# Key order set by ACT's writes, a new order of the engines' work, and output chains of four heads in an attention block with a routed linear layer

## The diff under test

Keys: within each of the first four tiles, exponentials of rows 0 to 3 and values are written by ACT in the order in which the moved tiles come out, so that the scores of rows 4 to 7 read K in runs of 32 neighbours; the last group's tiles are moved as well. The exponentials of rows 0 to 3 get a buffer of their own (`early`). Output: two chains of four heads for each group (the last group keeps chains of two), with three context buffers instead of four. The mask gets a buffer of its own and is taken right ahead of the first row maximum. The planner's constants are replaced, and the tables' and the mask's DMA issues are placed by it too.

```diff
-WARMING = {("turn_x", 0): 16, ("turn_x", 2): 8, ("turn_x", 4): 5, ("turn_x", 6): 3}
+WARMING = {("turn_x", 0): 16, **{("turn_x", t): 2 for t in range(1, NT)}}
...
 def moved_tiles(u):
-    return MOVED if u + 1 < NKV else 0
+    return MOVED
 def late_rows(u):
-    return range(4, NT) if u + 1 < NKV else range(NT - 1, 3, -1)
+    return range(4, NT)
-WHEN = {"turn_x": (-2.178, -2.067), "lora": (-2.59, 0.227), ...
+WHEN = {"turn_x": (-3.251, -2.566), "lora": (-2.804, 0.411), ...
+def first_head(u, h):
+    return 0 if u + 1 < NKV else h // 2 * 2
+def last_head(u, h):
+    return REP - 1 if u + 1 < NKV else h // 2 * 2 + 1
+def output_steps(u):
+    if u + 1 < NKV:
+        return [("output", u, n, h) for h in range(REP) for n in range(2)]
+    return [("output", u, n, h) for hs in ((0, 2), (1, 3)) for h in hs for n in range(2)]
...
-TAKES = {"low": 0.62, "stats": 1.7, "root": 0.3, ...
-LANDS = {"move": 2.6, "sums": 2.6, "load": 3.2, "store": 4.4, "x_own": 4.0}
-WAKES = {"PE": 0.235, "ACT": 0.18, "DVE": 0.15, "POOL": 0.12, "SP": 0.07}
+TAKES = {"stats": (1.67, 1.75), "root": (0.1, 0.2), ...
+WAKES = {"PE": 0.045, "ACT": 0.024, "DVE": 0.06, "POOL": 0.1, "SP": 0.017}
+ISSUES = {"move": 2.55, "sums": 2.55, "k": 0.6, ...
+ALONE = {"move": 4.1, "sums": 4.05, "k": 3.2, ...
+QUEUED = {"move": 1.3, "sums": 1.1, "k": 1.25, ...
...
         # exps, on ACT
-                nc.scalar.activation(probs[:, at], probs[:, at], ACT.Exp, bias=negmax[:, i:i + 1], scale=-1.0,
+                row, to = probs[:, at], probs[:, at]
+                if i < 4:
+                    row = row.rearrange("p (t b k) -> p t b k", t=i + 1, b=4)
+                    to = early[:, at].rearrange("p (t k b) -> p t b k", t=i + 1, b=4)
+                nc.scalar.activation(to, row, ACT.Exp, bias=negmax[:, i:i + 1], scale=-1.0,
                                      accum_out=sums[:, i:i + 1]).then_inc(exp_done, 1)
         # value_copy, on ACT
-                nc.scalar.activation(V_turned[:, c, :], place(step), ACT.Copy, scale=scale_v[:, KT - 1, u:u + 1]).then_inc(values_copied, 1)
+                to, ps = V_turned[:, c, :], place(step)
+                if c == 0:
+                    to, ps = to.rearrange("p (t k b) -> p t k b", t=4, b=4), ps.rearrange("p (t b k) -> p t k b", t=4, b=4)
+                nc.scalar.activation(to, ps, ACT.Copy, scale=scale_v[:, KT - 1, u:u + 1]).then_inc(values_copied, 1)
         # scores, on PE
                         if i >= 4 and lo == 0 and moved_tiles(u):
-                            keys = [ap.rearrange("p (j k b) -> p b j k", j=MOVED, b=4) for ap in keys]
+                            keys = [ap.rearrange("p (j b k) -> p b j k", j=MOVED, b=4) for ap in keys]
         # output, on PE
-                if e == 0:
+                if first:
                     take_ring(step)
                 else:
-                    need = rescaled_at["output", u, p, n, 0]
+                    need = rescaled_at["output", u, n, h - 1]
...
         # mask_rows, on DVE
-                own(nc.vector.tensor_copy(mask_row[:, TOKENS - P:TOKENS], rope_b[:, 0:P]))
+                own(nc.vector.tensor_copy(mask_row[:, TOKENS - P:TOKENS], mask_sb[:, :]))
         # row_max, on DVE
             def row_max(u, i):
+                if (u, i) == first_max:
+                    mask_rows()
         # the order of DVE
                     row_stats(*of)
-                    if of[0] == GROUPS - 1:
-                        mask_rows()
```

More of the change, by code:

```diff
@@ L92, in tensor_classes @@
         put("V", [("values", u, 1, j) for j in value_tiles(u, 1)], *when("values1"))
-        chains = [(p, n, e) for p in range(2) for e in range(2) for n in range(2)] if u + 1 < NKV else LAST_CHAINS
-        put("O", [("output", u, *x) for x in chains], *when("output"))
+        put("O", output_steps(u), *when("output"))
     put("N", [("finish", n) for n in range(2)], *WHEN["finish"])
@@ L112, in seconds @@
     if kind == "scores":
-        return 3 * sum(max(0.109, 0.4435e-3 * n) for n in (min(step[2] + 1, 4) * P, (step[2] - 3) * P) if n > 0)
+        return (0.28, 0.352, 0.526, 0.7, 0.98, 1.06, 1.24, 1.4)[step[2]]
     if kind == "values":
-        return 3 * max(0.109, 0.4435e-3 * (HALF - max(0, step[3] - 4 * step[2]) * P))
+        return (0.7, 0.527, 0.352, 0.282)[max(0, step[3] - 4 * step[2])]
     if kind == "turn":
-        return 0.11 * (4 - max(0, step[3] - 4 * step[2]))
-    return {"project": 0.455, "output": 0.455, "lora_a": 1.31, "base": 3.5, "turn_v": 0.44, "turn_hidden": 0.22}.get(kind, 0.44)
@@ L127 @@
-WAKES = {"PE": 0.235, "ACT": 0.18, "DVE": 0.15, "POOL": 0.12, "SP": 0.07}
-STALLED = 0.09
-TURNED = ("turn", "turn_v", "turn_x", "turn_hidden")
[L130 to L135, removed]
+        return 0.109 * (4 - max(0, step[3] - 4 * step[2]))
@@ new lines, in seconds @@
+    if kind == "project":
+        return 0.476 if step[2] == "q" else 0.463
+    return {"output": 0.478, "lora_a": 1.35, "base": 3.57, "turn_hidden": 0.22}.get(kind, 0.44)
+TAKES = {"stats": (1.67, 1.75), "root": (0.1, 0.2), "invert": (0.08, 0.16), "scale": (1.42, 1.46), "normalise": (0.71, 0.81), "inverse": (0.42, 0.52),
+         "add": (0.79, 0.88), "linear": (0.79, 0.88), "row": (0.6, 0.69), "most": (2.1, 2.19), "floor": (2.0, 2.1), "scale_inverse": (2.05, 2.14), "ratios": (1.05, 1.1),
+         "norm": (0.6, 0.7), "logits": (0.9, 1.0), "route_exp": (0.15, 0.25), "routing": (6.7, 6.85), "gather": (1.92, 2.02), "lora_read": (0.2, 0.3),
+         "context": (0.52, 0.63), "vt": (0.57, 0.75), "sum": (1.36, 1.29), "split": (1.93, 2.0), "context_low": (1.24, 1.29), "square": (0.63, 0.72),
+         "moved": (0.52, 0.63), "moved_low": (1.21, 1.29)}
@@ new lines @@
+RESCALES = {"k": (0.57, 0.68), "v": (0.57, 0.67), "q": (0.71, 0.82), "output": (0.72, 0.82)}
+TERMS = {"k": (2.3, 2.28), "q": (2.66, 2.67)}
+WEIGHT, LINEAR = (0.7, 0.63), (1.96, 2.0)
+WAKES = {"PE": 0.045, "ACT": 0.024, "DVE": 0.06, "POOL": 0.1, "SP": 0.017}
+STALLED, DRAINS = 0.082, 0.17
+ISSUES = {"move": 2.55, "sums": 2.55, "k": 0.6, "v": 0.6, "q": 0.55, "o": 0.55, "a": 0.6, "b": 0.4, "x_own": 0.6, "store": 0.4, "tables": 3.0, "mask": 1.3}
+ALONE = {"move": 4.1, "sums": 4.05, "k": 3.2, "v": 3.0, "q": 2.9, "o": 2.85, "a": 3.5, "b": 2.8, "x_own": 3.7, "store": 2.2, "tables": 5.5, "mask": 3.0}
@@ new lines @@
+QUEUED = {"move": 1.3, "sums": 1.1, "k": 1.25, "v": 1.2, "q": 0.9, "o": 0.85, "a": 1.6, "b": 0.75, "x_own": 1.8, "store": 0.3, "tables": 3.6, "mask": 0.4}
+X_LANDS = (6.6, 8.7, 10.4, 12.1)
+TURNED = ("turn", "turn_v", "turn_x", "turn_hidden")
+AHEAD, SPARE = 23.85, 0
+SLACK = {"square": 8.89, "moved": 56.48, "moved_low": 20.34, "ratios": 1.43, "stats": -1.65, "scale": 92.84, "normalise": 49.37,
+         "gather": -4.26, "logits": -47.57, "routing": 31.5, "lora_read": -112.15, "high": -24.18, "low": 23.66, "max": 5.76,
+         "exp": 2.05, "inverse": -8.57, "norm": 36.8, "rescale": 7.99, "terms": 1.95, "sum": -22.02, "split": -93.62, "read": 22.05,
+         "vt": -63.09, "turn_v": -22.47, "context": -16.34, "context_low": -23.88, "weight": 2.36, "first_weight": 64.09}
@@ L138, in chain @@
 def chain(step):
-    return step[:4] if step[0] in ("project", "output") else step
+    if step[0] == "output":
+        return *step[:3], first_head(step[1], step[3])
+    return step[:4] if step[0] == "project" else step
 def emptied(step):
@@ L242, in awaited @@
         if kind == "routing":
-            return [("route_exp",)]
+            return [("route_exp",), ("mask",)]
         if kind == "linear":
@@ L247, in awaited @@
             u, i = at
-            return [("scores", u, i)] + ([("inverse", u - 1, i // 4)] + ([("move", u - 1, i)] if i >= 4 else []) if u else [("normalise", NT - 1)])
+            return [("scores", u, i), ("mask",)] + ([("inverse", u - 1, i // 4)] + ([("move", u - 1, i)] if i >= 4 else []) if u else [("normalise", NT - 1)])
         if kind == "exp":
@@ L284, in awaited @@
         if kind == "add":
-            return [("output", *at, 1)]
+            u, n, h = at
+            return [("output", u, n, last_head(u, h))]
         if kind == "row":
@@ L300, in awaited @@
             return [("weight", *weights[n - LANDING])] if n >= LANDING else []
+        if kind == "tables":
+            return [("load", *weights[LANDING - 1])]
+        if kind == "mask":
+            return [("tables",)]
         if kind == "sums":
@@ L332, in wanted @@
         if kind in ("add", "linear", "row"):
-            return at_us[{"add": ("output", *at, 1), "linear": ("base", *at), "row": ("finish", *at)}[kind]] - SLACK["read"]
+            return at_us[{"add": ("output", *at[:2], last_head(at[0], at[-1])), "linear": ("base", *at), "row": ("finish", *at)}[kind]] - SLACK["read"]
         if kind == "vt":
@@ L376, in plan @@
                     "sums": [("sums", *r) for r in halves],
-                    "load": [("load", *uw) for uw in weights], "x_own": [("x_own",)], "store": [("store", n) for n in range(2)]}
```

(83 more changed lines are left out.)

89 lines of the change are left out of this document (49 added, 40 removed).

## The computation

```python
xn = layernorm(x)                                  # x: 2 x 1024 x 512
q = dequant_matmul(xn, qw_q, scales_q)             # 32 heads of 128; one scale for 128 inputs and an output
k = dequant_matmul(xn, qw_k, scales_k)             # 8 heads of keys, each for 4 heads of queries
v = dequant_matmul(xn, qw_v, scales_v)
q, k = rope(q), rope(k)
attn = softmax(causal(q @ k.T / sqrt(128)))
ctx = attn @ v                                     # 1024 x (32 * 128)
att = dequant_matmul(ctx, qw_o, scales_o)          # one scale for each head (128 inputs) and output
h = (xn @ A.T) * combine(top2(softmax(xn @ W_router.T)))
out = x + att + (xn @ W_base.T + b_base + 2 * h @ B)
```

## The kernel as it stood

| | |
|---|---|
| time, median of 3 (lowest, highest) | 346.99 us (346.63, 347.16) |
| the profiled execution: its time; its span on the slowest core | 349.16 us; 347.4 us |
| granted TensorE clock, mean over the cores' spans | 0.970 to 0.978 |
| PE busy in 0 to 20 us, 20 to 35 us | 7.21 us, 12.23 us |
| PE busy in 35 to 80, 80 to 120, 120 to 160 us | 41.90, 37.76, 37.47 us |
| PE busy in 160 to 200, 200 to 240, 240 to 280 us | 38.59, 39.29, 39.74 us |
| PE busy in 280 to 310, 310 to 330, 330 to 347.4 us | 28.79, 18.97, 10.14 us |
| longest single wait of PE | 11.2 us, for the first normalised rows |

### Its profile

How to read it: one execution, slowest core, us unless ns; L and a number is a source line. 1 busy time by engine, 2 the same in 40 slices (tenths; PEclk the granted TensorE clock), 3 DMA queues, 4 the chain that set the end, 5 groups by cost and what they waited for, 6 DMA issues and landing times.

```text
span 347.4 us, 5505 instructions; the slowest of 8 cores (342.4 to 347.4 us)
## 1 busy us (share of the span) xinstructions
PE 312.1 (90%) x1742; PEld 246.3 (71%) x1742; DVE 252.3 (73%) x570; ACT 252.0 (73%) x556; POOL 225.4 (65%) x268
## 2 busy tenths in 40 slices
PE   5096899999899989998999999999999999898974
PEld 2065769765866779687967896788677878697953
DVE  3814798796949477787867896688668966977655
ACT  1179973749967678699749975998779776977732
POOL 2469867948783769558845996498829990793400
PEclk9679999999999989999999999999999999999999
DMA  7957650346715703562425542563255223343101
GB/s 198 267 175 149 165 113 2 87 107 149 164 46 115 182 2 112 153 161 62 122 63 151 151 123 68 146 153 108 67 144 167 87 77 93 74 122 98 32 0 62
DMA packets 47342, 39.23 MB, mean 113 GB/s; under 512 B 4560, under 2 KB 36944, under 8 KB 47312
## 3 DMA queue, kind: packets, MB, share of 16 engines
q1 hardware_dynamic: 47168, 38.70, 42.6%
q10 hardware_dynamic: 144, 0.17, 0.4%
HBM read 26.79 MB, written 0.52 MB: 79 GB/s over the span
## 4 chain that ended last, share of the span: by engine, by line
PE 53%; ACT 14%; DVE 9%; SPq 8%; DMA 6%; POOL 4%; issue 4%; ACTq 0%; DVEq 0%; POOLq 0%
PE ring L1378 20%; PE O_ps L1378 10%; PE ring L1383 10%; PE ring L1384 8%; SPq L763 4%; ACT ring L1050 4%; ACT ring L1055 4%; DMA rope_b<-in_mask 3%; PE ring L1535 3%; ACT probs L1010 3%; DMA moved<-probs 2%; SPq L739 2%; ACT PT_high L950 2%; PE ring L1505 1%; DVE Y L1320 1%
## 5 line engine op out<-in xcount | busy, mean ns | idle before, releaser
L1383 PE MATMUL ring<-xnT_high,W 128*128 128x256 f32 (+1 forms) x256 | 89.5, 366 | 10.2 <-ACT ring L1050 3.3
L849 POOL TENSOR_SCALAR W<-landed 128x512 fp32r<-128x512 int32 x80 | 49.5, 618 | 51.4 <-PE ring L1384 43.7
L1384 PE MATMUL ring<-xnT_low,W 128*128 128x256 f32 (+1 forms) x256 | 82.8, 338 | 0.0
L1055 ACT ACTIVATE ring<-ring,ratios 128x256 f32<-128x256 f32 x160 | 63.6, 457 | 6.7 <-PE ring L1384 6.5
L1050 ACT ACTIVATE ring<-ring,ratios 128x512 f32<-128x512 f32 x96 | 60.7, 708 | 10.4 <-PE ring L1384 9.6
L1383 PEld LDWEIGHTS ring<-xnT_high,W 128*128 128x128 f32 x256 | 48.1, 188 | 26.2 <-ACT ring L1050 11.7
L1261 DVE CUSTOM_DVE_ANT_0 probs<-ring,mask_row 128x128 f32<-128x128 f32 (+5 forms) x64 | 48.0, 754 | 23.7 <-PE ring L1378 23.3
L1010 ACT ACTIVATE probs<-probs,negmax 128x128 f32<-128x128 f32 (+5 forms) x64 | 49.8, 779 | 15.9 <-DVE negmax L1261 15.1
L867 POOL TENSOR_TENSOR rope_a<-rope_a,rope_b 128x512 f32<-128x512 f32 x32 | 41.1, 1285 | 21.8 <-DVE rope_b L1247 14.8
L1384 PEld LDWEIGHTS ring<-xnT_low,W 128*128 128x128 f32 x256 | 48.3, 189 | 2.9
L950 ACT ACTIVATE PT_high<-ring 128x512 fp32r<-128x512 f32 (+1 forms) x68 | 29.7, 481 | 22.7 <-PE ring L1535 22.7
(11 more groups left out here) (137 smaller groups left out, 653.4 us busy)
## 6 DMA issues: line engine op xcount, KB each, us to landing
landed<-in_qw_q SPq DMA_DIRECT2D x32, 256.0 KB, 3.8
landed<-in_qw_o SPq DMA_DIRECT2D x32, 256.0 KB, 3.4
moved<-probs SPq DMA_DIRECT2D x112, 64.0 KB, 2.3
R_sb<-rinv_rows SPq DMA_DIRECT2D x64, 64.0 KB, 2.1
probs<-in_x SPq DMA_DIRECT2D x4, 512.0 KB, 7.4
landed<-in_qw_k SPq DMA_DIRECT2D x8, 256.0 KB, 3.5
landed<-in_qw_v SPq DMA_DIRECT2D x8, 256.0 KB, 4.0
landed<-in_w_base_t SPq DMA_DIRECT2D x4, 256.0 KB, 3.5
```

The lines of the kernel that those rows point to most:

```text
L849: nc.gpsimd.tensor_scalar(W[:, weight_slot(w), :], landed[:, m % LANDING, 0:HID], -ZERO, 1.0, ALU.add, ALU.mult).then_inc(weight_done, 1)
L1055: done = nc.scalar.activation(bank[:, two(n)], bank[:, two(n)], ACT.Copy, scale=by)
L1383: nc.tensor.matmul(dst, weights, high, start=first, stop=True, skip_group_check=True)
L1384: return nc.tensor.matmul(dst, weights, low, start=False, stop=True, skip_group_check=True)
```

## Expected

The prediction took TensorE (PE) as the limit from the second group of heads on, busy for 312.1 of 347.4 us. It summed 347.0 - 19.3 - 4 + 1 = 324.7, rounded to 324 us, with a range of 316 to 333 us.

## Measured

The edit saved 5.8% of the run time.

The changed kernel takes 326.16 us (median of 4, 325.32 to 329.59) where the kernel before took 346.81 in the same runs: a ratio of 0.942, 95% interval 0.935 to 0.950. The profiled execution of it took 325.32 us, with a span of 323.2 us on the slowest core.

What follows compares the result with a forecast made beforehand.

Steps and rivals of the forecast that it cites:

- the three terms of its sum: Summed on 347.0 us: 19.3 us less for K's reading, 4 us less for the mask, 1 us more for exposed rescalings.
- PE needs 19.3 us less, and I count all of it.: Scores of rows 4 to 7, first 512 keys: 84 matmuls each 0.23 us cheaper, 19.3 us less, counted in full.
- The mask holds the start, 4 us, since PE waits there too.: At the start DVE waits 4.64 us for the mask; its own buffer and later copy were to save 4 us.
- The longer chains cost 1 us.: First seven groups, two chains instead of four: 12.8 us more on ACT, beside PE's path; 1 us allowed for exposed rescalings.
- The new order is left at zero.: The changed order of work on the engines: it couldn't be priced and was counted as zero.
- The last group's moved tiles: Last group's tiles of keys moved by DMA instead of turned by PE: it couldn't be priced and was counted as zero.

## Looking back

### Why the prediction held in its total and missed in its steps

The forecast was 324 us in a range of 316 to 333, and the kernel took 326.2. The total came out well, in part by luck: each of the three terms of its sum came out otherwise when tried by itself, and the part put down at zero decided the outcome. (The terms as written add up to 324.7, so 325 and not 324.)

**The main cause.** The gain of 20.6 us is made by the new order of work together with the reading of K in runs of 32 neighbours; the reading alone, and all of the changed code without the planner's new constants, give little or nothing. All of the changed code under the planner's old constants took 346.5 us, as much as the kernel before (ratio 0.999): PE (TensorE) rested 45.1 us in place of 32.3, and almost the same matmuls kept it busy for 8.0 us more, in part at a lower granted clock. The new order with K read in steps of four again took 339.9 us; the key order alone, in the old order, took 341.4; both together take 326.2. So the key order is worth 5.4 us in the old order and 13.7 us in the new one (13.0 by the ratios to the kernel before). The old constants were sought for four chains and four buffers, and this shows that they don't fit, not that this one order is needed. Which of the new constants matters was not tried, nor what they give in the kernel before with nothing else changed.

**"PE needs 19.3 us less, and I count all of it."** The price of one product was right: matmuls that started 0.46 us apart start 0.23 us apart, and from start to start the 84 products that read K with a step took 38.8 us in the kernel before and 20.7 with the key order alone. The Trainium skill, page "SBUF — State Buffer", section "Door 1: The DMA port swizzle", says that accesses within one line of 16 bytes go at full rate and that each new line costs, and it names 4 fp32 as how far one can stride for free. This trace agrees with the first: a step of four f32 elements meets a new line each time, and costs 0.46 against 0.23 us; if the second means a step of four, the measurement decides against it. What failed is "count all of it". PE's small rest before the change was a sign that the other engines kept up with a slower PE, not that they would keep up with a faster one. With the key order alone PE's busy time fell by 15.0 us and its rest grew by 7.0 us. In one of the waits ACT, in a fixed order, waited 2.54 us at copies of tiles that a DMA hadn't brought, and PE waited 2.46 us for the 0.65 us rescaling behind them; in others PE waited for weights that come from POOL (2.9 us from 80 to 200 us, before 0.4).

**"The mask holds the start, 4 us, since PE waits there too."** Wrong as a cause. PE's long wait, 11.2 us for the first normalised rows, had ended at 17.76 us, ahead of DVE's copy of the mask at 21.32. With the mask's wait alone removed the kernel took 347.7 us (ratio 1.003, 0.999 to 1.007): the rows' scale factors still stood on POOL behind a weight for whose transfer it waited 3.4 us (3.9 us in the kernel before), and the second projection started at 30.24 us in place of 30.50. The changed kernel does reach the same amount of PE work 4 us earlier, at 31 instead of 35 us, but with POOL's order changed as well.

**"The longer chains cost 1 us."** Wrong in sign, by the measured times. With four chains again, planned anew, the changed kernel took 330.9 us, about 4 us more. The 28 added rescalings were nearly all off PE's path: it waited 2.7 us in all for rescalings of this kind, 2.1 us in the kernel before. That the chains themselves give the 4 us isn't shown: PE rested as long with four chains (31.8 us) as with two (32.3), and was busy for 5.5 us more with as many matmuls, at a lower granted clock (0.967 against 0.984 in the mean of the profiled cores).

**"The new order is left at zero."** This is the step that failed most, and it made up for others. For K's reading that is shown: without the new order it gave 5.4 us, with it 13.7. Key order and mask together in the old order gave 344.1 us, where these two terms alone would give 323.5.

**Not seen at all.** ACT's scattered exponentials are shown with 1.29 instead of 0.72 us for 512 columns. With them written plainly the kernel took 326.0 us, so this costs no time that these runs show, although ACT is busy for 36.6 to 38.7 of each 40 us from 80 to 280 us.

**The last group's moved tiles**, also left at zero, give nothing that these runs show: 324.9 us without them.

### What to carry to other kernels

When every engine runs a fixed order, work taken from the busiest one pays only as far as the others' orders let it: follow, for each engine, what stands ahead of the instruction that the busy engine will now ask for sooner. Before counting a removed wait at the start, look for the next transfer in the order of each engine between it and the first product. And try a part alone in the old kernel before crediting it with its durations; here two parts, K's reading and the mask, summed to 23 us on paper and gave 3 us in the old order.

### What the hardware showed that was not expected

ACT pays for scattered writes, but less than the duration shown for one: 512 exponentials written with a step of four f32 elements are shown with 1.29 us in the mean, in place 0.72 us. ACT's instructions overlap, as PE's do, and the distance to the next start is the price. ACT at the last of the early rows, first in the changed kernel, then in the one that writes them plainly:

```profile
193.03 1.26 ACT L1061 ACTIVATE early<-probs,negmax 128x512 f32<-128x512 f32 x1
194.05 0.24 ACT L1061 ACTIVATION_READ_ACCUMULATOR early<-probs,negmax 128x1 f32 x1
194.12 0.84 ACT L1061 ACTIVATE probs<-probs,negmax 128x640 f32<-128x640 f32 x1
```

```profile
194.61 0.73 ACT L1060 ACTIVATE early<-probs,negmax 128x512 f32<-128x512 f32 x1
195.23 0.20 ACT L1060 ACTIVATION_READ_ACCUMULATOR early<-probs,negmax 128x1 f32 x1
195.32 0.83 ACT L1060 ACTIVATE probs<-probs,negmax 128x640 f32<-128x640 f32 x1
```

From start to start that is 1.09 us against 0.71, and for all 32 early exponentials ACT's busy time differs by 4.6 us (263.7 and 259.1). The copy of the first four tiles of values, which reads PSUM with a step of 32 elements and writes neighbours, is no dearer than the plain copy of the other four in the same run: 0.73 us in the mean for either.

A wait of PE can cost it twice. The kernel before with key order and mask, in windows of 2 us (columns: stretch, length, busy us and instructions of PE, PEld, DVE, ACT, POOL, granted clock, DMA share, GB/s):

```profile
106.00:108.00 2.00, 1.59 (x6) 0.67 (x4) 1.95 (x5) 1.60 (x5) 0.62 (x1) 1.00 0.60 101
108.00:110.00 2.00, 0.00 (x0) 0.00 (x0) 1.97 (x6) 0.58 (x1) 0.57 (x1) 0.82 0.98 249
110.00:112.00 2.00, 1.90 (x5) 1.52 (x6) 0.76 (x3) 0.64 (x1) 1.83 (x3) 0.50 0.88 146
...
114.00:116.00 2.00, 2.00 (x7) 1.71 (x7) 0.60 (x2) 0.55 (x2) 1.65 (x2) 0.50 0.82 215
116.00:118.00 2.00, 2.00 (x10) 1.58 (x10) 0.12 (x1) 1.68 (x3) 1.83 (x3) 0.98 0.67 191
```

PE had nothing to do for some 2.5 us, 2.22 of them in one wait, and from 110 to 116 us it was granted 1.2 instead of 2.4 GHz while busy for 5.9 us: by that about 3 us of work are lost (an estimate, half of the 5.9), more than the wait. In the kernel before with the key order alone a wait of 2.46 us was followed by the full clock (1.00 from 116 to 122 us), so not every such wait is answered in this way.
